# Tanh of u kept in its product's PSUM bank; the layer norm shift as four small VectorE operations

**Trace summary.** The page is one execution under the profiler, slowest core; times in us unless marked ns, Lnnn a source line. Parts: engine busy times, 40 slices in busy tenths (PEclk is TensorE's granted clock), DMA queues, the critical chain, the costliest instruction groups (busy, mean ns, idle before and its releaser), DMA issues.

```text
span 2901.8 us, 38253 instructions
## 1 busy us (share of the span) xinstructions
PE 2040.7 (70%) x10696; PEld 948.0 (33%) x10696; DVE 2541.8 (88%) x3453; ACT 1629.8 (56%) x2900; POOL 2021.8 (70%) x1380
## 2 busy tenths in 40 slices
PE   2877677786877767687786768778676877856554
PEld 2543234242433423233342323334232333422111
DVE  2246898999999999999999999999999999999997
ACT  1356565665656656565665656466565646656542
POOL 0005596876858687685868768586776858788897
PEclk8778788887877888787788878778887878878765
DMA  4013333332343233234323323432332343233340
GB/s 134 8 32 89 70 95 71 90 82 57 80 95 95 66 94 79 60 80 95 95 66 94 77 61 80 95 95 66 94 73 66 80 95 87 67 87 87 87 101 16
DMA packets 166905, 227.86 MB, mean 79 GB/s; under 512 B 31089, under 2 KB 83217, under 8 KB 166738
## 3 DMA queue, kind: packets, MB, share of 16 engines
q1 hardware_dynamic: 166738, 226.27, 32.5%
HBM read 175.24 MB, written 50.99 MB: 78 GB/s over the span
## 4 chain that ended last, share of the span: by engine, by line
POOL 37%; issue 32%; DVE 14%; PE 7%; ACT 6%; SPq 1%; DMA 1%; POOLq 1%; DVEq 0%; ACTq 0%
POOL bu L431 30%; DVE hp L849 6%; POOL hp L440 4%; DVE hp L858 3%; POOL xt L420 2%; PE front L976 2%; ACT da L606 1%; POOL gate L453 1%; DVE stats L758 1%; PE front L1008 1%; PE front L1004 1%; DVE pre L822 1%; ACT z L497 1%; ACT stage L509 1%; PE acc L1085 1%
## 5 line engine op out<-in xcount | busy, mean ns | idle before, releaser
L431 POOL TENSOR_TENSOR bu<-rep,b_rep 128x512 f32<-128x512 f32 x1024 | 1570.4, 1543 | 643.3 <-DVE hp L849 611.6
L849 DVE TENSOR_TENSOR_SCAN hp<-da,bu 128x512 f32<-128x512 f32 x1024 | 1234.4, 1211 | 146.8 <-ACT da L606 125.9
L606 ACT ACTIVATE da<-rep,a_col 128x504 f32<-128x504 f32 x1024 | 698.4, 685 | 490.9 <-DVE hp L849 470.9
L858 DVE TENSOR_TENSOR hp<-hp,c_rep 128x512 f32<-128x512 f32 x832 | 648.6, 781 | 0.0
L1085 PE MATMUL acc<-hp,sel_red 128*32 128x512 f32 x2048 | 366.9, 797 | 367.2 <-DVE hp L858 367.1
L976 PE MATMUL front<-xm,w_in 128*128 128x512 f32 x512 | 311.0, 741 | 42.1 <-ACT stage L509 26.6
L440 POOL TENSOR_TENSOR hp<-hp,c_rep 128x512 f32<-128x512 f32 x192 | 255.1, 1329 | 0.0
L446 POOL TENSOR_TENSOR stage<-stage,u 128x512 f32<-128x512 f32 x64 | 102.6, 1603 | 183.2 <-DVE stage L842 183.2
L1085 PEld LDWEIGHTS acc<-hp,sel_red 128*32 128x32 f32 x2048 | 45.5, 122 | 559.0 <-DVE hp L858 302.0
L970 PE MATMUL front<-ident,z 128*128 128x128 f32 x256 | 64.0, 416 | 167.0 <-ACT z L497 85.5
L976 PEld LDWEIGHTS front<-xm,w_in 128*128 128x128 f32 x512 | 108.2, 234 | 213.3 <-issue 118.7
(11 more groups left out here) (111 smaller groups left out, 2964.6 us busy)
## 6 DMA issues: line engine op xcount, KB each, us to landing
rep<-staged SPq DMA_DIRECT2D x512, 256.0 KB, 6.2
staged<-stage SPq DMA_DIRECT2D x64, 512.0 KB, 3.8
xt<-in_x SPq DMA_DIRECT2D x16, 512.0 KB, 6.1
gate<-gate_rows SPq DMA_DIRECT2D x32, 256.0 KB, 4.0
xz<-in_x SPq DMA_DIRECT2D x16, 512.0 KB
x_rows<-xt SPq DMA_DIRECT2D x16, 512.0 KB, 4.8
x_keep<-x_rows SPq DMA_DIRECT2D x16, 512.0 KB, 4.3
out_x<-gate SPq DMA_DIRECT2D x16, 512.0 KB, 3.2
```

The costliest lines, as they stand in the source:

```text
L431: nc.gpsimd.tensor_tensor(bu[:, k % BU_RING], rep4[:, c % 2, 1, q], b_rep[:, g], ALU.mult).then_inc(bu_ready, 1)
L606: nc.scalar.activation(seqs(da[k % 2][:])[:, :, 1:T], seqs(rep4[:, c % 2, 0, q])[:, :, 1:T], ACT.Exp, scale=a_col[:, u:u + 1]).then_inc(da ...
L849: v.tensor_tensor_scan(hp[:, k % HP_RING], da[k % 2][:], bu[:, k % BU_RING], 0.0, ALU.mult, ALU.add).then_inc(scanned, 1)
L858: v.tensor_tensor(slot, slot, c_rep[:, k // QD % NG], ALU.mult).then_inc(ch_ready, 1)
```

**Starting point.**

| | before |
|---|---|
| time, median of 3 runs | 2904.72 us (2902.89 to 2908.75) |
| profiled execution: time | 2903.64 us |
| its span | 2901.8 us |
| VectorE (DVE) busy | 2541.8 us, 88% |
| TensorE (PE) busy | 2040.7 us, 70% |
| GpSimd (POOL) busy | 2021.8 us, 70% |
| ScalarE (ACT) busy | 1629.8 us, 56% |
| mean granted TensorE clock | 0.804 of full speed |

**Reference program.**

```python
# layer norm, three times per token: attention input, attention output, Mamba input
m, v = mean(x), var(x);  xn = (x - m) / sqrt(v + eps)        # = x * rstd + shift, shift = -m * rstd
# Mamba, DI = 512, N = 16, 4 taps
x_in, z = split(xn @ in_proj.T)
u  = silu(causal_conv4(x_in) + conv_b)
dt_r, B, C = split(u @ x_proj.T);  dt = softplus(dt_r @ dt_proj.T + dt_b);  A = -exp(A_log)
h  = h * exp(dt * A) + (dt * u) * B                          # over t, per channel and state
y  = sum_n(h * C) + u * D_param
x  = x + gate * ((y * silu(z)) @ out_proj.T)
```

**Modification.** Tanh of `u` goes to the product's own PSUM bank (ScalarE has read the bank already), where the final silu operation reads it; before, it went to the SBUF tile `u2` and silu worked in place. The bank's product counts as taken only after silu and no more after the convolution, and a semaphore `convolved` tells ScalarE that the taps are added. The waits that protect `u2` move from ScalarE's tanh to VectorE's silu. Apart from this, the norm's shift, one operation on 4 columns, becomes four `tensor_scalar` operations on one column each.

```diff
             def conv_last_tap(j, products, m):
                 products.ready(act, f"U{m}")
                 if m >= 2:
-                    act.wait_ge(u_ready, j * IC + (m - 1))
+                    products.taken(act, f"U{m - 2}")
...
             def tanh_u(j, products, m):
-                products.taken(act, f"U{m}")
-                if not isinstance(j, int) or j > 0:
-                    act.wait_ge(dtu_ready, j * IC - (IC - m - 1))
-                    if m < 2:
-                        act.wait_ge(skip_added, j * IC - (IC - m - 1))
-                    else:
-                        act.wait_ge(u_kept, j * 2 - (3 - m))
-                nc.scalar.activation(u2[:, m], pre[:, m % 2], ACT.Tanh, scale=0.5).then_inc(thu_ready, 1)
+                act.wait_ge(convolved, j * IC + (m + 1))
+                nc.scalar.activation(products.bank(f"U{m}")[:], pre[:, m % 2], ACT.Tanh, scale=0.5).then_inc(thu_ready, 1)
...
             def norm_shift(which, count):
                 vec.wait_ge(rstd_ready[which], count + 1)
-                v.scalar_tensor_tensor(out=shift[:, which], in0=mv[:, which, :, 0:1], scalar=-1.0, in1=rstd[:, which], op0=ALU.mult, op1=ALU.mult).then_inc(shift_ready[which], 1)
+                for s in range(SUB):
+                    ins = v.tensor_scalar(shift[:, which, s], mv[:, which, s, 0:1], rstd[:, which, s], -1.0, ALU.mult, ALU.mult)
+                ins.then_inc(shift_ready[which], 1)
...
             def conv(j, products, m):
-                ins.then_inc(products.taken_sem(f"U{m}"), 1)
+                ins.then_inc(convolved, 1)
...
-            def silu_u(j, m):
+            def silu_u(j, products, m):
                 vec.wait_ge(thu_ready, j * IC + (m + 1))
-                v.scalar_tensor_tensor(out=u2[:, m], in0=u2[:, m], scalar=1.0, in1=pre[:, m % 2], op0=ALU.add, op1=ALU.mult).then_inc(u_ready, 1)
+                if not isinstance(j, int) or j > 0:
+                    vec.wait_ge(dtu_ready, j * IC - (IC - m - 1))
+                    if m < 2:
+                        vec.wait_ge(skip_added, j * IC - (IC - m - 1))
+                    else:
+                        vec.wait_ge(u_kept, j * 2 - (3 - m))
+                v.scalar_tensor_tensor(out=u2[:, m], in0=products.bank(f"U{m}"), scalar=1.0, in1=pre[:, m % 2], op0=ALU.add, op1=ALU.mult).then_inc(products.taken_sem(f"U{m}"), 1)
```

More of the change, by code:

```diff
@@ L220, in build @@
         thh_ready, thz_ready, thu_ready = sem("thh_ready"), sem("thz_ready"), sem("thu_ready")
-        pre_ready, u_ready = sem("pre_ready"), sem("u_ready")
+        pre_ready, convolved = sem("pre_ready"), sem("convolved")
         sp_abs, sp_exp, sp_ready, dtu_ready = sem("sp_abs"), sem("sp_exp"), sem("sp_ready"), sem("dtu_ready")
@@ L444, in times_step @@
                 products.taken(pool, f"DT{m}")
-                pool.wait_ge(u_ready, j * IC + (m + 1))
+                products.taken(pool, f"U{m}")
                 nc.gpsimd.tensor_tensor(stage[:, m % 2, 1], stage[:, m % 2, 0], u2[:, m], ALU.mult).then_inc(dtu_ready, 1)
@@ L551, in conv_last_tap, with keep_u @@
                 if m >= 2:
-                    act.wait_ge(u_ready, j * IC + (m - 1))
+                    products.taken(act, f"U{m - 2}")
                 nc.scalar.activation(pre[:, m % 2], products.bank(f"U{m}"), ACT.Identity, scale=conv_w[:, m, TAPS - 1:TAPS], bias=conv_b[:, m:m + 1]).then_inc(pre_ready, 1)
             def tanh_u(j, products, m):
-                products.taken(act, f"U{m}")
-                if not isinstance(j, int) or j > 0:
-                    act.wait_ge(dtu_ready, j * IC - (IC - m - 1))
-                    if m < 2:
-                        act.wait_ge(skip_added, j * IC - (IC - m - 1))
-                    else:
-                        act.wait_ge(u_kept, j * 2 - (3 - m))
-                nc.scalar.activation(u2[:, m], pre[:, m % 2], ACT.Tanh, scale=0.5).then_inc(thu_ready, 1)
-            def keep_u(j, n):
-                act.wait_ge(u_ready, j * IC + IC)
+                act.wait_ge(convolved, j * IC + (m + 1))
+                nc.scalar.activation(products.bank(f"U{m}")[:], pre[:, m % 2], ACT.Tanh, scale=0.5).then_inc(thu_ready, 1)
+            def keep_u(j, products, n):
+                products.taken(act, f"U{2 + n}")
                 if not isinstance(j, int) or j > 0:
@@ L665, in middle_step @@
                     if k == KEEP_AT[n]:
-                        keep_u(j, n)
+                        keep_u(j, products, n)
                 for g in range(2):
@@ L907, in middle_step @@
                 if k in SILU_AT:
-                    silu_u(j, SILU_AT.index(k))
+                    silu_u(j, products, SILU_AT.index(k))
                 for m in range(2):
@@ L1056, in x_dbl @@
                 for m in range(IC):
-                    pe.wait_ge(u_ready, j * IC + (m + 1))
+                    products.taken(pe, f"U{m}")
                     ins = t.matmul(products.bank("XD")[0:R + 2 * NS, :], w_xp[:, m], u2[:, m], start=(m == 0), stop=(m == IC - 1))
```

**Forecast.** VectorE was taken to bound the kernel, its scans waiting mainly for ScalarE's decay. The terms 39.6 - 1 - 6 - 6 = 27 us less gave 2878 us, between 2860 and 2902.

**Effect.** The edit hardly moved the run time (+0.31%).

| | before | after |
|---|---|---|
| time, median of 20 runs each | 2903.11 us (2891.29 to 2908.75) | 2914.88 us (2902.12 to 2919.7) |
| ratio after / before, 95% interval | | 1.0031 (1.0019 to 1.0044) |
| profiled execution: time, span | 2903.64, 2901.8 us | 2910.21, 2908.4 us |
| VectorE busy | 2541.8 us | 2504.8 us |
| VectorE idle (span less busy) | 360.0 us | 403.6 us |

The kernel became 0.3% slower, though VectorE has 37 us less to do. Its idle time grew by 43.6 us; TensorE's busy time grew by 74 us with the same instructions, at a lower granted clock.

What follows compares the result with a forecast made beforehand.

Steps and rivals of the forecast that it cites:

- Silu falls to about 0.67 us, 39.6 us less on VectorE: Silu of u on VectorE, 1291 ns in the mean, falls with tanh in PSUM: 64 x 0.618 = 39.6 us less.
- The shift as four operations costs 48 x 0.02 = 1 us more, so nothing: Norm's shift, 599 ns for four columns, becomes four 156 ns operations, 0.62 us if none waits for GpSimd: 1 us more.
- The later U2 and U3 cost 0.4 us a tile, 6 us: U2 and U3 get banks only after silu of U0 and U1; some 0.4 us per tile reaches the scans, 6 us.
- 15% of the gain comes back as waits for `da`, 27 us remain: Of VectorE's 39.6 us, 6 us return as scans' waits for ScalarE's decay; all terms together leave 27 us less.
- The way to the other side: each one-column operation waits for GpSimd, 2964 us: In the norm's shift, each operation takes 0.6 us, adding 86 us: about 2964 us; chance of slower 0.09.

**Why the forecast failed.**

**The main cause.** The shift of the norm at scan unit 17, made four operations, sets VectorE back by 0.41 us there; that puts TensorE's work later against its clock, its products run at the lower clock where others wait for them, and each tile grows by 3.4 us instead of 0.4. Tanh in PSUM with the old shift makes the tile only 2.4 us shorter than before, so the kernel with both got slower. With tanh in PSUM and the old shift the kernel took 2877.8 us; with four operations at unit 17 alone 2916.9; with all shifts four operations and six useless products a tile that keep TensorE's clock high in units 20 to 24, 2875.8 us. The kernel before took 2903.1 us and the changed one 2914.9 us.

How it runs, in one tile. This is the timeline of the kernel with tanh in PSUM and the old shift, called tanh alone below (start us, length us, engine, line, operation [idle before <- releaser]); scan unit 16 of this tile starts at 1465.74:

```profile
1472.22 0.14 DVE L761 SCALAR_TENSOR_TENSOR shift<-mv,rstd 128x4 f32<-128x4 f32 x1
...
1482.50 1.11 PE L970 MATMUL front<-ident,z 128*128 128x128 f32 x4 [3.76 <-DVE prob L783]
...
1488.18 1.35 PE L1085 MATMUL acc<-hp,sel_red 128*32 128x512 f32 x8
...
1489.46 0.66 PE L1032 MATMUL yb<-vv,probT 128*64 128x34 f32 x16
...
1490.06 0.66 PE L1016 MATMUL front<-ident,prob 128*128 128x128 f32 x4
...
1490.84 0.59 ACT L521 COPY probT<-front 128x512 f32<-128x512 f32 x1 [0.64 <-PE front L1016]
```

And the changed kernel, in which unit 16 of the same tile starts at 1475.91:

```profile
1482.39 0.55 DVE L762 TENSOR_SCALAR shift<-mv,rstd 128x1 f32<-128x1 f32 x4
...
1493.08 1.11 PE L972 MATMUL front<-ident,z 128*128 128x128 f32 x4 [4.17 <-DVE prob L785]
...
1498.76 1.94 PE L1087 MATMUL acc<-hp,sel_red 128*32 128x512 f32 x8
...
1500.62 1.08 PE L1034 MATMUL yb<-vv,probT 128*64 128x34 f32 x16
...
1501.63 0.77 PE L1018 MATMUL front<-ident,prob 128*128 128x128 f32 x4
...
1502.53 0.59 ACT L521 COPY probT<-front 128x512 f32<-128x512 f32 x1 [1.75 <-PE front L1018]
...
1504.15 1.22 DVE L851 TENSOR_TENSOR_SCAN hp<-da,bu 128x512 f32<-128x512 f32 x1 [1.09 <-ACT da L600]
```

Subtract the start of unit 16 from each row. The transposes (`ident,z`) start 16.76 us into the stretch, and 17.17 us after the change: 0.41 us later, since TensorE waits for VectorE (`prob`), 4.17 us in place of 3.76. But the transposes of the probabilities (`ident,prob`) start at 24.32 and at 25.72, which is 1.40 us later. The 0.99 us between is TensorE's own: the sums (L1085, L1087) took 1.94 us for 1.35, the next products 1.08 us for 0.66. ScalarE, which copies `probT` ahead of its next decays, waits 1.75 us for 0.64, and the scan of unit 25 then waits 1.09 us for `da`, where tanh alone has no wait.

The granted clock says why (us, then busy us of PE, PEld, DVE, ACT and POOL with counts, PEclk, DMA share, GB/s). First the changed kernel, in three stretches, then, in the stretch that answers to the second, the kernel with tanh alone and the one with the six useless products:

```profile
1480.90:1489.90 9.00, 8.01 (x90) 4.90 (x86) 8.79 (x21) 5.49 (x12) 4.75 (x4) 1.00 0.38 116
1492.40:1501.40 9.00, 6.50 (x34) 2.94 (x34) 8.87 (x19) 6.55 (x19) 5.13 (x4) 0.50 1.07 257
1501.90:1510.90 9.00, 6.74 (x56) 3.34 (x55) 7.83 (x11) 6.17 (x10) 6.52 (x4) 1.00 0.46 86
```

```profile
1482.23:1491.23 9.00, 6.91 (x40) 3.59 (x41) 8.87 (x19) 6.94 (x20) 4.90 (x3) 0.63 1.07 250
```

```profile
1472.70:1481.70 9.00, 7.66 (x46) 3.56 (x46) 8.91 (x19) 7.18 (x21) 5.16 (x4) 1.00 1.06 249
```

The kernel before pays at this place too. These are the same stretches of two of its tiles in a row, each followed by the scan of unit 25 in that tile:

```profile
1322.70:1331.70 9.00, 6.91 (x35) 3.28 (x36) 8.87 (x19) 6.55 (x19) 4.88 (x3) 0.50 1.07 255
...
1334.07 1.22 DVE L849 TENSOR_TENSOR_SCAN hp<-da,bu 128x512 f32<-128x512 f32 x1 [1.11 <-ACT da L606]
```

```profile
1493.03:1502.03 9.00, 6.93 (x41) 3.67 (x42) 8.87 (x19) 7.21 (x21) 4.88 (x3) 0.66 1.07 249
...
1503.18 1.22 DVE L849 TENSOR_TENSOR_SCAN hp<-da,bu 128x512 f32<-128x512 f32 x1
```

In the first the clock is at 0.50 throughout, TensorE's sums in units 22 and 23 last 1062 ns each, and the scan waits 1.11 us for `da`. In the second the clock comes back early enough for them, they last 627 ns in the mean, and the scan doesn't wait. Before, that scan waited in seven of ten steady tiles, with the change in all ten, with tanh alone in none.

The tile has other such places. Median time from the scan of a unit to that of the next, over six tiles, in us:

| unit | before | tanh alone | changed | changed, gaps of TensorE filled |
|---|---|---|---|---|
| 1 | 2.41 | 2.42 | 3.17 | 2.41 |
| 17 (the shift) | 2.58 | 2.58 | 2.99 | 2.99 |
| 24 | 2.73 | 1.69 | 2.86 | 1.69 |
| 36 | 3.13 | 3.13 | 3.83 | 3.14 |
| 47 and 48 | 3.43 | 3.43 | 4.27 | 3.44 |

Against the kernel before, the changed one saves 2.2 us a tile at units 29, 33 and 34, where silus and one of the shifts stand, and loses 3.3 us at units 1, 17, 24, 36, 44, 47 and 48 (means of the third to the twelfth period). The waits that grew at units 1 and 36 are VectorE's for TensorE's scores, by 0.7 and 0.6 us.

The 0.41 us of unit 17 is paid in the last column too; what it drew behind it is gone in the median, also at units 1, 36, 47 and 48, where nothing was filled. It is not gone for good: in two of the ten tiles unit 36 took 3.83 us again, units 47 and 48 took 4.28 us, and the period from unit 0 of that tile was 170.8 and 170.4 us. That fits a tile that had settled in step with the clock: its period is 170.67 us with the change, time after time, and 167.0 to 167.6 us with tanh alone from the third period to the twelfth. A kernel with one-operation shifts and six small scratch writes behind the shift of unit 17 also showed a period of 170.66 us, between the only two steady tiles in which its unit 24 was slow. Why the clock's pattern and the tile settle at just this period was not tested, nor was it shown whether 0.4 us of other VectorE work at unit 17 would do the same; those six writes made the unit only 0.07 us longer.

**Point by point:**

- *Silu falls to about 0.67 us, 39.6 us less on VectorE.* Right: 680 ns, 82.6 - 43.5 = 39.1 us. With both inputs in SBUF silu lasted up to 1764 ns and ended behind the GpSimd operation that ran beside it; with one of them in PSUM it lasted at most 693 ns. The Trainium skill, page "SBUF — State Buffer", section "Who interferes with whom", says that a VectorE instruction with two SBUF inputs contends with a GpSimd instruction that reads SBUF, and that one with at most one SBUF input doesn't, outside the modes that use two ports. The traces agree.
- *The shift as four operations costs 48 x 0.02 = 1 us more, so nothing.* This is the step that failed. The busy time was right (27.1 us for 28.8), its place wasn't looked at. The 599 ns are a mean over three places: 0.14 us at unit 17, where GpSimd is idle, and up to 1.23 us elsewhere, where it isn't. What the four operations save at unit 29 (0.3 us in the median, beside tanh) VectorE gives back at unit 30 (4.10 us for 3.77), where it waits 0.33 us for a product of TensorE; what they add at unit 17 stays, and is multiplied. Beside tanh the term is 37 us. With the old silu it was 9 us: there TensorE's slow products met another place, and in six of ten tiles unit 38 took 3.6 us or more instead of some 2.2.
- *The later U2 and U3 cost 0.4 us a tile, 6 us.* Mis-sized. With tanh alone the scan of unit 31 waits 0.64 us a tile for `da`, some 10 us in all; in the kernel before it doesn't wait, nor in one where a short operation stood for silu and the bank was released early. That last kernel took 2839.7 us, 38 us less than tanh alone for about the same VectorE work; how much of this the early release gives is not separated from the clock's pattern. With tanh still in SBUF the longer hold alone cost 10 us too, but no scan of unit 31 waited there; its tiles were slow at units 47 and 48, where TensorE's sums ran at the lower clock, so that number is no measure of this term.
- *15% of the gain comes back as waits for `da`, 27 us remain.* The sum of these terms, 2878 us, is what tanh alone measured (2877.8). That is in part luck. Its waits for `da` did not grow, they were 120.2 us for 124.7. Its tile is 2.4 us shorter than before, but 0.75 us of this, some 12 us over 16 tiles, is at unit 24, where TensorE's clock happened to come back in time. Against that, its first scan began 9 us later than before (254.9 against 245.8 us). None of these stood in the sum.
- *The way to the other side: each one-column operation waits for GpSimd, 2964 us.* It didn't happen: they lasted 189 to 215 ns, none more. The time ended on the slower side by another way, which wasn't among the rivals.

**What to carry to other kernels.**

Where an operation is split or merged, read it instance by instance, not by its mean: the one that doesn't wait pays in full for what the others save. In a loop whose TensorE runs near gaps of some microseconds, a shift of 0.4 us can move which products meet the low clock, so look at the granted clock of the stretches that others wait for, and compare tile periods; here one part of a change cost 9 us alone and the other gave 25 us alone, and both together cost 12 us. Time the parts apart.

**What the runs showed of the hardware.**

- With both changes the tile period settled at 170.67 us, the same within 0.02 us for ten tiles, while the kernel before varied between 169.0 and 170.7 us, and tanh alone between 167.0 and 167.6 us.
- Useless TensorE work made the kernel faster: six products of 128x512 per tile, 2914.9 to 2875.8 us. Four of them, with a 2.28 us gap left behind them, made no such difference (2909.5 us).
- The same products took 1.94 us at a granted clock of 0.50 and 1.06 us at 1.00; a scan behind them then waited 1.09 us for ScalarE's decay, or not at all.
- A one-column `tensor_scalar` on VectorE lasted 189 to 215 ns with GpSimd busy or not. One of 2x256 lasted 803 to 807 ns where it started while GpSimd was at work, and 270 to 274 ns where GpSimd was idle at its start.
- One-column memsets in a row add next to nothing: six delayed the next scan by 0.07 us.
